# A routed two-layer block: the emission order of the last two batches' units rewritten

**Profile.** How to read it: one execution, slowest core, us unless ns; L and a number is a source line. 1 busy time by engine, 2 the same in 40 slices (tenths; PEclk the granted TensorE clock), 3 DMA queues, 4 the chain that set the end, 5 groups by cost and what they waited for, 6 DMA issues and landing times.

```text
span 1147.8 us, 16390 instructions
## 1 busy us (share of the span) xinstructions
PE 1054.4 (92%) x6109; PEld 577.8 (50%) x6110; DVE 667.8 (58%) x1215; ACT 319.0 (28%) x446; POOL 580.3 (51%) x565
## 2 busy tenths in 40 slices
PE   6987889999999999999999997888999999999587
PEld 5975545454554454554545532247555555555232
DVE  2332363668778878687787785644334433443366
ACT  2411022223224142322232242220233333333121
POOL 1000005624877776787768778367455445545100
PEclk8988999999999999999999997698899999999799
DMA  5893049479572490571501306523899999984798
GB/s 186 292 397 130 0 152 407 172 272 371 184 275 111 157 335 5 208 288 48 201 28 54 117 15 242 186 104 135 302 353 335 375 352 342 370 315 165 306 419 340
DMA packets 93051, 259.60 MB, mean 226 GB/s; under 512 B 13727, under 2 KB 14111, under 8 KB 92208
## 3 DMA queue, kind: packets, MB, share of 16 engines
q1 hardware_dynamic: 40112, 145.26, 34.6%
q10 hardware_dynamic: 31872, 62.92, 14.4%
q0 software_dynamic: 20992, 50.42, 11.7%
HBM read 128.93 MB, written 138.00 MB: 233 GB/s over the span
## 4 chain that ended last, share of the span: by engine, by line
PE 80%; DMA 7%; DVE 6%; issue 2%; POOL 2%; ACT 2%; SPq 1%; POOLq 0%; ACTq 0%; DVEq 0%
PE banks L1215 18%; PE banks L1223 11%; PE banks L1726 10%; PE banks L1737 6%; PE banks L1712 6%; DMA e_eo<-y_d 5%; PE banks L1308 5%; PE banks L1378 5%; PE banks L1396 4%; PE banks L1237 3%; PE banks L1335 2%; DVE t_nmx L1005 1%; PE banks L1209 1%; PE banks L399 1%; ACT t_probs L807 1%
## 5 line engine op out<-in xcount | busy, mean ns | idle before, releaser
L1596 POOL DMA_INDIRECT y_d<-e_eo,e_ids x128 | 124.6, 973 | 130.7 <-DVE e_eo L1665 98.9
L704 POOL TENSOR_TENSOR t_psum<-t_psum,t_probs 128x512 f32<-128x512 f32 x112 | 141.0, 1291 | 33.2 <-ACT t_probs L807 31.9
L1005 DVE TENSOR_REDUCE t_nmx<-banks 128x4 f32<-128x2048 f32 x56 | 128.1, 2288 | 40.7 <-PE banks L1308 40.7
L807 ACT ACTIVATE t_probs<-banks 128x2048 f32<-128x2048 f32 x56 | 105.2, 1878 | 148.2 <-PE banks L1381 148.2
L716 POOL DMA_INDIRECT xs_d<-r_norm,r_xaddr x96 | 95.9, 999 | 42.4 <-issue 26.6
L747 POOL DMA_INDIRECT ids_d<-r_tokk,r_addr x84 | 83.0, 988 | 49.0 <-DVEq L1158 26.9
L676 POOL TENSOR_TENSOR f_rstd<-f_veps,mhalf 128x2 f32<-128x2 f32 x24 | 17.0, 707 | 148.6 <-DVE f_veps L906 148.6
L1712 PE MATMUL banks<-ident,e_xg 128*128 128x128 f32 x512 | 72.1, 285 | 5.0 <-DMA e_xg<-xs_d 4.7
L1308 PE MATMUL banks<-b_key,b_qry 32*128 32x512 f32 x448 | 64.1, 641 | 13.1 <-DVE t_nmx L1005 11.3
L704 POOL TENSOR_TENSOR t_psum<-t_probs,t_probs 128x512 f32<-128x512 f32 x56 | 71.9, 1320 | 7.0 <-ACT t_probs L807 6.5
L1378 PE MATMUL banks<-b_qry,b_key 32*128 32x512 f32 x448 | 63.9, 640 | 8.4 <-ACT t_probs L807 8.4
(11 more groups left out here) (225 smaller groups left out, 1757.0 us busy)
## 6 DMA issues: line engine op xcount, KB each, us to landing
xs_d<-zero ACTq DMA_DIRECT2D x32, 1024.0 KB, 8.4
e_xg<-xs_d SPq DMA_DIRECT2D x32, 1024.0 KB, 10.6
y_d<-zero ACTq DMA_DIRECT2D x24, 1024.0 KB
e_xg<-y_d SPq DMA_DIRECT2D x16, 768.0 KB, 14.4
e_eo<-y_d SPq DMA_DIRECT2D x16, 768.0 KB, 14.8
wo<-in_wud SPq DMA_DIRECT2D x8, 768.0 KB, 7.3
wupT<-in_wud SPq DMA_DIRECT2D x8, 768.0 KB, 6.9
wdnT<-in_wud SPq DMA_DIRECT2D x8, 768.0 KB, 7.5
```

Source lines behind the costliest of these rows:

```text
L704: ins = g_.tensor_tensor(psum0[:, q, :], first[:, q, :], probs[s % NP][:, q, :], ALU.add)
L807: A(probs[s % NP][:, :, :], quad[:, :, :], ACT.Exp, scale=SCALE1).then_inc(W["exp_ok"], 1)
L1005: V.tensor_reduce(nmx[g][:, m, :], quad[:, :, :], axis=AX.X, op=ALU.max, negate=True).then_inc(W["mx_ok"], 1)
L1596: g_.indirect_dma_start(out=y_d, out_offset=bass.IndirectOffsetOnAxis(ap=ids[:, HC * p + n:HC * p + n + 1], axis=0), in_=eo[u][:, n, :], i ...
```

**Starting point.**

| | us |
|---|---|
| median of 3 launches | 1152.73 |
| lowest and highest | 1150.15 to 1153.82 |
| profiled execution | 1149.63 |
| its span | 1147.8 |

**Task.**

```python
x = x + tanh(g_xattn[0]) * retention(layernorm(x), ctx, ctx)   # 4 heads, |masked scores summed over the batches| clipped at 1
x = x + tanh(g_ffn[0])   * (relu(n @ W_up.T) @ W_down.T + sum(softmax(top2(n @ W_gate.T))) * (n @ W_expert))   # n = layernorm(x)
# attention over features: 8 heads of 32 rows, softmax over 512 features
qh, kh, vh = (t.reshape(b * 8, 32, 512) for t in (layernorm(x), ctx, ctx))
x = x + tanh(g_xattn[1]) * einsum('bmn,bcn->bcm', softmax(einsum('bdm,bdn->bmn', qh, kh) / sqrt(32)), vh)
# routed experts: 64 experts, top 6, room for 256 tokens in each, plus a shared branch
scores = sigmoid(n @ w_gate); idx = top_k(scores, 6); w = scores[idx] / sum
x_disp = zeros(64, 256, 512).at[expert, place].set(n[token])
out_r  = (silu(g_r) * v_r) @ w_down          # g_r, v_r = split(x_disp @ w_up)
x = x + tanh(g_ffn[1]) * (shared(n) + sum(w * out_r[expert, place]))
```

**Change tried.** From the unit behind F.down1/6 on, the list ENDING is another permutation of the same units; ORDER and the first part of ENDING stay. Among what moves: R.send0/5 to R.x3/5 and the indices of batches 5 and 6 (R.send), the scores of batch 7 (L.S0a to L.S4b, now all behind T.V6/6), T.Q and T.V of batch 6, and the end: L.rows0/7 and L.rows1/7 stand ahead of R.send0/6 to R.send3/6, and in VectorE's queue tile 0's L.sigmoid0 stands ahead of L.stats1, and L.slots0 and L.places0 ahead of L.sigmoid1. The matmul unit F.up gets one more wait, in batch 0 alone, for weights that F.logits waits for ahead of it there. No instruction of the computation is added or removed.

```diff
--- before.py
+++ after.py
@@ -445,20 +445,20 @@
 T.M0/5 R.norm/4 F.x1b/6 T.Q0/5 R.turnA/4 F.stats2/6 R.turnB/4 R.keep/4 F.next/6 R.x2/3 T.Q1/5 T.sum0a/5 R.gates/4 F.turn2A/6 F.norm2/6
 R.send2/3 R.send3/3 F.turn2B/6 T.S5/5 R.x3/3 T.V0/5 F.logits/6 T.V1/5 F.best/6 T.S6/5 F.upA/6 R.sigmoid/4 T.S7/5 T.P1/5 F.upB/6 R.hot/4
 T.Q2/5 F.weight/6 T.M1/5 F.expert0/6 F.keys/6 T.Q3/5 F.expert1/6 R.pos/4 R.slots/4 R.places/4 T.Q4/5 T.sum0b/5 T.sum0c/5 F.down0/6 T.Q5/5
-F.down1/6 T.V2/5 R.send0/4 T.Q6/5 F.stats3/6 F.norm3/6 T.A0/5 T.Z0/5 T.V3/5 F.out0/7 T.sum1a/5 T.Q7/5 F.stats/7 F.out1/7 T.V4/5 T.sum1b/5
-T.S0/6 T.V5/5 F.norm/7 T.cT/6 T.S1/6 F.gateA/7 T.sum1c/5 F.turnA/7 T.S2/6 T.A1/5 T.add0/5 R.send1/4 T.V6/5 T.V7/5 T.Z1/5 F.turnB/7 F.gateB/7
-T.S3/6 T.P0/6 T.add1/5 R.acc/5 R.x0/4 R.stats/5 F.x1a/7 T.S4/6 R.x1/4 T.M0/6 R.norm/5 F.x1b/7 T.Q0/6 R.turnA/5 F.stats2/7 R.turnB/5 R.keep/5
-F.next/7 R.x2/4 T.Q1/6 T.sum0a/6 R.gates/5 F.turn2A/7 F.norm2/7 R.send2/4 R.send3/4 F.turn2B/7 T.S5/6 R.x3/4 T.V0/6 F.logits/7 T.V1/6
-F.best/7 T.S6/6 F.upA/7 R.sigmoid/5 T.S7/6 T.P1/6 F.upB/7 R.hot/5 T.Q2/6 F.weight/7 T.M1/6 F.expert0/7 F.keys/7 T.Q3/6 F.expert1/7 R.pos/5
-R.slots/5 R.places/5 T.Q4/6 T.sum0b/6 T.sum0c/6 F.down0/7 T.Q5/6 F.down1/7 T.V2/6 R.send0/5 T.Q6/6 F.stats3/7 F.norm3/7 T.A0/6 T.Z0/6 T.V3/6
-T.sum1a/6 T.Q7/6 T.V4/6 T.sum1b/6 L.S0a/7 L.S0b/7 T.V5/6 T.cT/7 L.S1a/7 L.S1b/7 T.sum1c/6 L.S2a/7 L.S2b/7 T.A1/6 T.add0/6 R.send1/5 T.V6/6
-T.V7/6 T.Z1/6 L.S3a/7 L.S3b/7 L.P0/7 T.add1/6 R.acc/6 R.x0/5 R.stats/6 L.S4a/7 L.S4b/7 R.x1/5 L.M0/7 R.norm/6 L.Q0a/7 L.Q0b/7 R.turnA/6
-R.turnB/6 R.keep/6 R.x2/5 L.Q1a/7 L.Q1b/7 R.gates/6 R.send2/5 R.send3/5 L.S5a/7 L.S5b/7 R.x3/5 L.V0/7 L.V1/7 L.S6a/7 L.S6b/7 R.sigmoid/6
-L.S7a/7 L.S7b/7 L.P1/7 R.hot/6 L.Q2a/7 L.Q2b/7 L.M1/7 L.Q3a/7 L.Q3b/7 R.pos/6 R.slots/6 R.places/6 R.x0/6 R.x1/6 R.x2/6 R.x3/6 L.Q4a/7
-L.Q4b/7 L.Q5a/7 L.Q5b/7 L.V2/7 L.Q6a/7 L.Q6b/7 L.A0/7 L.V3/7 L.Q7a/7 L.Q7b/7 L.V4/7 L.V5/7 L.A1/7 L.add0/7 L.V6/7 L.V7/7 L.up0/7 L.up1/7
-L.add1/7 L.stats0/7 L.stats1/7 R.send0/6 R.send1/6 R.send2/6 R.send3/6 L.norm0/7 L.norm1/7 L.turn0/7 L.turn1/7 L.gates0/7 L.gates1/7
-L.sigmoid0/7 L.sigmoid1/7 L.hot0/7 L.hot1/7 L.pos0/7 L.pos1/7 L.up2/7 L.up3/7 L.up4/7 L.up5/7 L.up6/7 L.up7/7 L.slots0/7 L.slots1/7
-L.places0/7 L.places1/7 L.rows0/7 L.rows1/7
+F.down1/6 T.V2/5 T.Q6/5 F.stats3/6 F.norm3/6 T.A0/5 T.Z0/5 T.V3/5 T.cT/6 T.sum1a/5 T.Q7/5 T.V4/5 T.sum1b/5 F.out0/7 T.S0/6 F.stats/7
+F.out1/7 T.V5/5 T.S1/6 F.norm/7 F.gateA/7 T.S2/6 T.sum1c/5 T.A1/5 T.add0/5 F.turnA/7 T.V6/5 T.V7/5 T.Z1/5 R.send0/4 F.turnB/7 T.add1/5
+F.gateB/7 R.acc/5 R.send1/4 T.S3/6 T.P0/6 R.stats/5 F.x1a/7 T.S4/6 R.norm/5 R.x0/4 T.M0/6 F.x1b/7 T.Q0/6 F.stats2/7 R.x1/4 F.norm2/7
+R.turnA/5 R.turnB/5 T.Q1/6 R.gates/5 F.turn2A/7 F.turn2B/7 T.sum0a/6 R.keep/5 T.V0/6 T.S5/6 R.sigmoid/5 F.best/7 F.logits/7 F.upA/7 T.S6/6
+F.weight/7 F.expert0/7 T.V1/6 T.Q2/6 R.hot/5 F.expert1/7 R.x2/4 T.S7/6 T.P1/6 T.sum0b/6 F.upB/7 R.pos/5 R.slots/5 R.send2/4 T.Q3/6 T.M1/6
+F.down0/7 T.Q4/6 R.send3/4 R.x3/4 R.places/5 F.keys/7 T.sum0c/6 F.down1/7 F.stats3/7 T.Q5/6 F.norm3/7 T.V2/6 T.V3/6 T.Q6/6 T.V4/6 T.Z0/6
+T.Q7/6 T.A0/6 T.V5/6 T.V6/6 L.S0a/7 L.S0b/7 L.S1a/7 L.S1b/7 L.S2a/7 L.S2b/7 L.S3a/7 L.S3b/7 L.S4a/7 L.S4b/7 T.sum1a/6 T.Z1/6 L.P0/7 L.S5a/7
+L.S5b/7 L.M0/7 T.V7/6 L.Q0a/7 T.sum1b/6 T.A1/6 L.Q0b/7 L.S6a/7 T.add0/6 T.sum1c/6 R.send0/5 R.send1/5 L.S6b/7 L.S7a/7 T.add1/6 L.S7b/7
+L.Q1a/7 L.Q1b/7 R.stats/6 L.Q2a/7 L.Q2b/7 L.Q3a/7 R.turnA/6 F.next/7 R.send2/5 R.turnB/6 L.P1/7 R.norm/6 R.x0/5 R.sigmoid/6 R.x1/5 R.x2/5
+R.hot/6 R.slots/6 L.M1/7 R.x3/5 T.cT/7 L.Q3b/7 R.send3/5 R.gates/6 L.A0/7 L.V0/7 L.V1/7 L.Q4a/7 R.places/6 L.Q4b/7 L.add0/7 L.V2/7 R.x0/6
+L.Q5a/7 L.stats0/7 L.norm0/7 R.pos/6 L.V3/7 L.Q5b/7 L.V4/7 L.Q6a/7 R.x1/6 L.Q6b/7 L.A1/7 L.sigmoid0/7 L.add1/7 L.stats1/7 L.hot0/7 L.V5/7
+L.Q7a/7 L.Q7b/7 L.norm1/7 L.slots0/7 L.places0/7 R.keep/6 R.x2/6 R.x3/6 L.rows0/7 L.V6/7 L.V7/7 L.up0/7 L.up1/7 L.sigmoid1/7 L.hot1/7
+L.turn0/7 L.gates0/7 L.rows1/7 L.pos0/7 L.turn1/7 R.send0/6 L.gates1/7 R.send1/6 R.send2/6 L.pos1/7 L.up2/7 L.up3/7 L.up4/7 L.up5/7 L.up6/7
+L.up7/7 R.acc/6 R.send3/6 L.slots1/7 L.places1/7
 """.split()]
 
 NW = 3
@@ -1280,6 +1280,8 @@
         def f_up(half):
             def stage(b):
                 pe.wait_ge(W["x2T_ok"], 2 * b + 2)
+                if b == 0:
+                    pe.wait_ge(v["ffn_in"], 16 * 4)
                 by_features(open_bank(f"F.up{'AB'[half]}", b), wupT, normT, half).then_inc(W["up_mm"], 1)
             return stage
 
```

**Effect.** The edit cost 0.57% of the run time.

| kernel | median us | runs | range us |
|---|---|---|---|
| before | 1153.49 | 10 | 1150.15 to 1155.16 |
| after | 1160.24 | 10 | 1156.61 to 1161.98 |

The ratio is 1.0057, with a 95% interval of 1.0043 to 1.0070: slower by about 6.6 us. The profiled execution of the kernel after took 1162.09 us (span 1160.1 us). Up to 680 us the traces hardly differ: PE is busy for 636.3 us before and 636.9 us after, and the feed-forward product of the step ahead of the change starts at 590.7 and 590.8 us. So the one more wait of F.up in batch 0 does not show.

A forecast was written before the change was run, and what follows sets the result against it. TensorE was taken as full until about 680 us, leaving only the last attention and hand-over to gain. Idle -8, clock -5, rows -1.5 and stall +9 gave about -5.5 us: 1147 us, range 1134 to 1162.

The forecast's parts named there:

- Less idle in attention: Last batch's attention, 680 to 740 us: the new order closes about 8 us of TensorE's 11.8 us idle time.
- A steadier PE giving back 5 us of clock: Same stretch of attention: a steadier TensorE may get back about 5 us of granted clock.
- 1.5 us for the rows: Hand-over to the experts: with tile 0 routed first, the last rows may end 1 to 2 us sooner.
- 9 us of stall: Expert pair 4: indices behind the rows end about 15 us later, near 828 us, delaying its loads; 9 us new stall.
- The way to the other side: Batch 7's scores keep TensorE idle and its clock down, nothing won 680 to 760 us, stall remains: 1161 us; slower 0.32.

**Why the prediction was wrong, and where it was right.**

The prediction said 1147 us, with a range of 1134 to 1162 us, and faster as the likeliest side. Measured were 1160.2 us, 0.57% slower (0.43 to 0.70%). The time lies inside the range, but on the other side of the kernel before.

**The main cause of the slower time, foreseen and nearly rightly sized.** The new order puts the 12 index DMAs of batch 6 behind the last rows in GpSimd's queue. SyncE's queue, which issues every load of the experts, waits for all indices before it goes on with pair 4. The last index was issued at 828.97 us instead of 812.51 us, and TensorE waited 8.2 us for the rows of pair 4, where the prediction had 9. It left out what follows: after the wait the matmuls ran at a granted clock of 0.50 for 4 us (16 of one kind took 2.98 us instead of 1.88 us), 3.0 us more. Two runs isolate it. The kernel before with these indices alone moved behind the last rows took 1163.0 us, 0.88% more than unmoved. The kernel after with them moved into GpSimd's idle gap took 1151.5 us, 8.7 us less (7.3 by the ratios to the kernel before), and the wait was gone: at a ratio of 0.9994 (0.9982 to 1.0006) that is the whole loss against the kernel before. The Trainium skill bears on how such a chain is read: "Perfetto Trace Analysis", Summary: the profiler window per engine type, says that the row of a DMA issued by GpSimd ends with the making of its descriptors and does not hold the data's movement. The trace agrees: the index DMA's row is 0.97 us long, and the chain has it landed 2.13 us after the row's start.

**Less idle in attention: right.** The prediction counted on 8 us less idle from 680 to 740 us. The idle time fell from 11.8 to 2.7 us, by 9.1.

**A steadier PE giving back 5 us of clock: wrong.** From 680 us to the end of attention the granted clock meant 0.79 before and 0.79 after. In other executions it meant 0.74 with the old order of attention and 0.74 to 0.75 with the new one. Filling the gaps with these matmuls did not raise it. At 0.79 attention ended at 759.9 us in the old order and 751.7 in the new one, at 0.74 to 0.75 at 764.6 us in the old (one execution) and 755.8 to 759.6 us in the new. The 764.6 and the 759.6 us are of executions that were some 3.4 us late at 594 us already, ahead of all that moved. At a like clock and a like start the new order ends attention sooner by 8 us at the higher mean and by 5 to 6 us at the lower one, no more than the idle time that went.

**The step that failed most: an earlier end of attention was booked as an earlier start of the experts, beside a stall that was counted from a start only 1 us sooner.** The sum took 8 and 5 us off for attention and 1.5 us for the rows, and added 9 us of stall. These 9 us came from pair 4's rows landing at 836 us and TensorE wanting them at 827 us, 1 us sooner than before. If the indices still end near 828 us, all that TensorE gains ahead of pair 4 only lengthens this wait. By the prediction's own figures pair 4 then starts at 836 us against 828.27 us before, which is 8 us slower and near 1160 us, whatever attention gives. Measured were 837.37 us. For the gain to count, GpSimd's queue would have had to end sooner too, and it ended later.

In the profile after attention ended 8.1 us sooner, but the experts started 2.2 us later. Nothing of the gain arrived, for three reasons. The prediction did not look at the first two, and had the third the other way round.

- The loads of the stored norms (what the experts' shared branch reads). The shared branch needs them right behind attention. SyncE's unit that loads the first 3 MB of expert weights had moved from 695 us to 727 us, directly ahead of them, and rows of batches 5 and 6 went out on the same DMA engines then; TensorE waited 8.0 us (DMA share 1.00 from 740 to 760 us). The 32 matmuls behind the wait then took 9.77 us instead of 7.17 us, at a granted clock of 0.72. With the weights early again this wait was gone and the time 5.1 us lower (4.5 by the ratios), 1155.1 us. "DMA: Bandwidth & Descriptors" of the Trainium skill, Issuing engines are not separate DMA queues, says that transfers from different issuing engines run on the same 16 DMA engines and interleave. The trace agrees: from 740 to 760 us the transfers issued by SyncE took 68.5% of the engines' time and those issued by GpSimd 30.7%.
- The tiles of batch 7's routing one after the other. From its first shared product to the last, TensorE needed 41.3 us before (759.8 to 801.1 us) and 46.5 us with that order and no wait for the norms (759.6 to 806.0 us): each tile's serial steps on VectorE, and its 0.6 us step on GpSimd, now come after each other. With the tiles together again TensorE needed 40.5 us (756.2 to 796.7 us). That alone won no time, as the next point shows.
- GpSimd's queue, which held the rows back as well. The prediction had the rows 1 to 2 us sooner; the last one was issued at 798.31 us against 797.19 us before, 1.1 us later. Six rows of batch 6 now waited, with the last rows behind them, for GpSimd's step of the second tile at 774.84 us, and its input came behind the first tile's scores on VectorE (the first of them at 772.3 us). The experts' first loads were issued at 801.08 us. With the 5.75 us that such a load took in the kernel before, an estimate, the experts could not have started before about 807 us, however early TensorE was ready. With the norms in time and the tiles together, TensorE was ready at 796.7 us and waited 10.8 us for the last rows, which stood behind other indirect DMAs of 1.28 us each, and the kernel took 1152.4 us, no less than before. With six of the twelve indices behind the rows the experts started at 802.0 instead of 807.5 us, and the time fell from 1152.4 to 1146.5 us.

**The way to the other side that the prediction named.** It gave 1161 us for the case that nothing is won in attention and the stall remains. The measured 1160.2 us lie close to that number, but its condition did not hold: the idle time went and attention ended 8.1 us sooner. What was won was lost again behind attention.

**The sum.** Measured in the two profiles at the last down product: +2.2 us at the experts' start, -1.4 us because the first transposes then ran faster (5.4 instead of 6.8 us, as no wait stood ahead of them), +8.2 us of wait for pair 4 and +3.0 us of lower clock behind it make the 12.1 us to a tenth. The profiled execution of before lay low and that of after high; the medians differ by 6.7 us. With the indices and the weights both moved back out of the way the kernel took 1147.1 us, 0.38% faster than before (0.18 to 0.57%). That this is the predicted number is luck, as the prediction held a stall of 9 us and this kernel has none. Where its 0.38% come from is not shown: its profiled execution took 1149.6 us, the same as that of before, and its experts started at 806.35 us against 805.85 us. The earlier end of attention is the likely source.

**What to carry to other kernels.**

A gain ahead of a hand-over counts only up to the next thing that the hand-over waits for: walk each queue (here those of SyncE and GpSimd) from the gained stretch to the next stage's start and name what comes in last, before the gain enters the sum. Where a stall is counted from one clock time to another, a gain ahead of it moves only the time at which the wait begins, and the wait takes the gain back: the two do not add. A low-priority unit pushed to the end of a queue is not free when another queue waits on its count: here 15 us of indices behind the last rows held back a load four pairs on. An idle gap in that queue takes such work at no cost, as long as nothing on the path stands right behind it.

**What the runs showed of the hardware that was not expected.**

The granted clock of one stretch differs between executions with the same order of matmuls. TensorE's list from 680 to 740 us is the same in the kernel after and in the three kernels that moved only its indices, only its weights, or both, and its idle time there is 2.7, 2.7, 2.6 and 2.5 us. The clock from 720 to 740 us was 0.81, 0.62, 0.50 and 0.61, and attention ended at 751.7, 755.8, 759.6 and 755.8 us. Of the 7.9 us between the first and the third, 3.3 us were there at 594 us already, with a granted clock of 1.00 from 580 to 600 us in both; what else these executions differ in is not shown. A single profile can thus not price a change in this stretch to better than several us; the medians and their intervals have to.

After a wait of 8 us TensorE came back at the lower of its two clock levels, 1.2 GHz (granted clock 0.50 from 837.4 to 841.3 us): eight transposes took 1.97 us where they take 1.02 us otherwise. That added 3.0 us to the 8.2 us of the wait. Shorter waits were followed by slower matmuls too: after 2.6 us of wait for the norms 32 products took 8.86 us instead of 7.17 us, and after the 4.7 us ahead of the experts in the kernel before, the first transposes took 6.8 us instead of 5.4 us.
